# Attention of two transformer layers on eight cores: scores and maxima by row groups, another order in the head, and products with v of 33 columns

## The chip, the cores and the metric

One Trainium2 chip. The kernel runs on its 8 cores, each with four of the 32 sequences (two pairs), and the cores exchange nothing. The metric is the device time in microseconds of the slowest core. Lower is better.

## The reference, cut to what matters

x is [32, 128, 512], the condition is [32, 1024]. Two layers follow each other, H = 16 heads of 32. All is float32.

```python
# layer 0: linear attention
xn = layernorm(x); q, k, v = xn @ Wq + bq, xn @ Wk + bk, xn @ Wv + bv
k = where(mask, -inf, k); v = where(mask, 0, v)
q = softmax(q, over the 32 of a head); k = softmax(k, over the tokens)
y = q @ (k^T v)                                  # per head
# layer 1: softmax attention
att = einsum('bnhl,bmhl->bnmh', q, k) + (1 - mask) * -1e6
y = einsum('bnmh,bmhl->bnhl', softmax(att, over m), v * mask)
# both layers
scale, shift = split(silu(cond) @ emb_W + emb_b)
x = x + silu(layernorm(y) * (1 + scale) + shift) @ out_W + out_b
```

## The kernel before, in words

A unit u is one pair of sequences in one layer: units 0 and 1 are layer 0, units 2 and 3 are layer 1 (pairs p = 0, 1). s is the sequence in the pair, c one of C = 4 chunks of 128 features (4 heads). For accuracy most products are split: an operand is an upper part of fp32r (`w_hi`, `xT_hi`, `u_hi`) and a remainder (`w_lo`, ...), and a product is hi*hi + hi*lo + lo*hi. The engines' programs are written out by hand, in order, and meet in counting semaphores.

SyncE's queue streams 32 pieces of 512 KB (weights and the condition's matrices) into a ring of four slots `raw`; a piece is issued when the one four places earlier has been used. In the same queue stand, for each pair of layer 1, `spread_k` and `spread_q`: DMAs that copy K and Q of each head j of a chunk into block-diagonal tiles `k_wide` and `q_wide`, so that one product over 128 rows gives the scores of four heads in 512 columns. spread_k(0) stands ahead of the stream pieces 26 to 29, spread_q(0) ahead of the last two.

GpSimd clears these tiles (`clear_wide`, L407), lowers most weights (`lower`, L402: remainder = raw - upper), does square roots (`root`, `y_root`), adds biases (`bias_res`, L388) and masks v. ScalarE casts upper parts (`upper`, L497), half of each transposed x (`x_scale`, `x_upper`), exponentials (`expose`, L591).

VectorE's head: memsets, `x_stats(0)`, `x_norm(0)` (L1079), KW's first lowering (`lower_weight`, L1106), `x_scale`, `x_parts(0)` (cast at L1095), `rows_parts(1)` (L1302), `offsets()` (L1295: two operations on one row each that turn the mask of layer 1 into score offsets), the lowering of QW, `rows_parts(0)`, then the softmaxes. TensorE's head: `keep_warm` (L692), `turn_x(0)`, `k0` (by_columns L736, L741: 256 columns; 12 products and one row of biases for each of four blocks), `q0` (by_rows L715, L717: 512 columns), embedding (`embed`, L860, four column groups), `v_rows`, and so on.

Layer 1's attention for a pair: `rough(p, n)` for eight chunks n = 4s + c: the offset row (L908) and Q_hi times k_wide (L910), 512 columns, in bank (n + 2) % 4; VectorE's `maxima` takes the negative maximum of each head (L1178), `turn_max` transposes all 32 (L916), `split_shift` makes two bf16 rows of each (L1185, L1187). `scores(p, n)`: three fp32r products with q_wide (L928) and four bf16 products that add the shift (L932), in bank n % 4. `expose` is exp with the result in `prob`. `times_v(p, n)`: four f32 products (L953), one for each head, whose moving operand is v of that head with a column of ones (33 columns) and those of two heads more (WIDE = 3, 99 columns); the 66 extra columns are overwritten by the next product. The order is scores(n), times_v(n - 2). Behind it come `y_read_out`, `y_norm`, `turn_y`, `z_form`, tanh, `u_form`, `u_lower`, and `out_rows` (L839, L844).

## Time and profile before

| | |
|---|---|
| three timed runs | 202.46, 203.15, 203.9 us; median 203.15 |
| profiled execution | span 201.1 us (core 2, the slowest; cores 196.7 to 201.1); its own device time is not listed apart, so the runs' median stands for it, 2.05 us over the span |
| TensorE busy | 176.5 us, 88% of the span |
| VectorE, ScalarE, GpSimd busy | 141.8, 64.5, 74.6 us |
| DMA | 23.35 MB, mean 116 GB/s |

A busy TensorE (PE) is one with at least one product under way; PEld is its weight load, which overlaps. DVE is VectorE, ACT ScalarE, POOL GpSimd, SP SyncE, and a q behind an engine's name is its queue of instructions. L12 is line 12 of the kernel before. An f32 product is recorded as two MATMULs (two passes). "Idle before" is the time for which the engine had nothing under way, with what ended it.

### The profile page before, as it was taken

Reading aid. Unit: us, or ns where it says so; the run is one execution under the profiler, and the core shown is the slowest. Engines: PE = TensorE matmul, PEld = TensorE weight load, DVE = VectorE, ACT = ScalarE, POOL = GpSimd, SP = SyncE. Lnnn points to the kernel's source line nnn. Section 1 sums busy time; section 2 is a strip of 40 time slices with the busy share of each in tenths; the row PEclk is TensorE's granted clock in tenths of the full one; section 3 lists DMA queues with packets and bytes.
Section 4 is the critical chain, followed back from the end, with each engine's and each line's share of the span. In section 5 each row is a group of like instructions: output and inputs, shape, how many; then the busy total and the mean of one; then the engine's idle time right before and its main releaser. Section 6 shows DMA issues by size and latency. Waiting matters only on the chain.

```text
span 201.1 us, 3529 instructions; the slowest of 8 cores (196.7 to 201.1 us)
## 1 busy us (share of the span) xinstructions
PE 176.5 (88%) x1128; PEld 145.8 (72%) x1128; DVE 141.8 (71%) x280; ACT 64.5 (32%) x104; POOL 74.6 (37%) x73
## 2 busy tenths in 40 slices
PE   6647809999997888869989799999999999999993
PEld 6647707766896666768949467678999787788971
DVE  4489998896598999877795539842657897223771
ACT  0292141116425137364124100355322410334440
POOL 2259775490091823919890201104614020201100
PEclk9996976999999999999999999999999999999999
DMA  4999056326884060231458995000005093100002
GB/s 98 284 318 337 23 183 236 108 100 209 259 259 114 7 205 1 68 140 46 166 108 226 256 195 161 0 3 0 0 3 104 11 173 83 52 3 0 0 0 104
DMA packets 12331, 23.35 MB, mean 116 GB/s; under 512 B 1173, under 2 KB 7317, under 8 KB 12186
## 3 DMA queue, kind: packets, MB, share of 16 engines
q1 hardware_dynamic: 12024, 23.09, 40.4%
q8 instruction: 9, 0.15, 0.3%
q10 hardware_dynamic: 290, 0.05, 0.2%
q14 instruction: 8, 0.07, 0.1%
HBM read 18.94 MB, written 1.05 MB: 99 GB/s over the span
## 4 chain that ended last, share of the span: by engine, by line
PE 57%; DVE 24%; issue 8%; DMA 6%; POOL 1%; ACT 1%; DVEq 1%; SPq 0%; POOLq 0%; ACTq 0%
PE bank_y L839 4%; PE bank_y L953 4%; DMA raw<-stream 4%; PE bank_t L953 4%; PE bank_t L860 4%; DVE rows_raw L1295 3%; PE bank_a L928 3%; PE bank_a L736 3%; PE bank_a L715 3%; PE bank_b L928 3%; PE bank_b L715 3%; DMA res<-x 3%; DVE yz L1216 2%; DVE xt L1079 2%; PE bank_b L736 2%
## 5 line engine op out<-in xcount | busy, mean ns | idle before, releaser
L402 POOL TENSOR_TENSOR w_lo<-raw,w_hi 128x1024 fp32r<-128x1024 f32 x13 | 32.0, 2477 | 27.5 <-ACT w_hi L497 27.5
L736 PE MATMUL bank_a<-xT_hi,w_hi 128*128 128x256 f32 x64 | 17.2, 300 | 2.8 <-DVE xT_hi L1095 2.8
L497 ACT CAST w_hi<-raw 128x1024 fp32r<-128x1024 f32 x16 | 16.1, 1043 | 7.7 <-PE bank_a L757 4.7
L412 POOL TENSOR_TENSOR v<-v,cols_sb 128x512 f32<-128x512 f32 x4 | 4.5, 1117 | 33.9 <-DVE v L1148 33.9
L736 PE MATMUL bank_a<-xT_hi,w_lo 128*128 128x256 f32 x64 | 16.8, 293 | 0.0
L736 PEld LDWEIGHTS bank_a<-xT_hi,w_hi 128*128 128x128 f32 x64 | 12.7, 199 | 3.1 <-issue 3.1
L692 PE MATMUL bank_a<-ident 128*128 128x128 f32 x80 | 11.9, 318 | 1.9 <-POOL ident L421 1.9
L692 PEld LDWEIGHTS bank_a<-ident 128*128 128x128 f32 x80 | 11.5, 233 | 1.9 <-issue 1.9
L736 PEld LDWEIGHTS bank_a<-xT_hi,w_lo 128*128 128x128 f32 x64 | 12.8, 200 | 0.0
L1216 DVE TENSOR_SCALAR yz<-yz,y_moments,y_rstd 128x512 f32<-128x512 f32 x8 | 10.0, 1248 | 3.6 <-POOL y_rstd L379 3.6
L715 PE MATMUL bank_b<-w_hi,xT_hi 128*128 128x512 f32 x16 | 7.5, 470 | 5.5 <-DVE bias_rows L1302 5.5
L376 POOL TENSOR_TENSOR y_rstd<-y_moments,eps 128x1 f32<-128x1 f32 x8 | 1.9, 239 | 25.6 <-DVE y_moments L1212 25.6
L741 PE MATMUL bank_a<-xT_lo,w_hi 128*128 128x256 f32 x64 | 11.0, 296 | 0.0
L591 ACT ACTIVATE prob<-bank_a,score_off 128x512 f32<-128x512 f32 x8 | 5.5, 688 | 15.9 <-PE bank_a L932 15.7
L1226 DVE TENSOR_SCALAR yz<-bank_y,film 128x128 f32<-128x128 f32 x28 | 9.5, 399 | 1.1 <-PE bank_y L825 1.1
L1201 DVE RECIPROCAL y_sum<-bank_y 128x16 f32<-128x16 f32 (+1 forms) x5 | 1.2, 233 | 12.6 <-PE bank_y L953 12.6
L715 PE MATMUL bank_a<-w_hi,xT_hi 128*128 128x512 f32 x24 | 9.7, 403 | 0.0
L388 POOL TENSOR_TENSOR res<-res,wide_rows 128x1024 f32<-128x1024 f32 x4 | 9.7, 2429 | 0.0
L741 PEld LDWEIGHTS bank_a<-xT_lo,w_hi 128*128 128x128 f32 x64 | 9.4, 203 | 0.3 <-issue 0.2
L860 PE MATMUL bank_t<-raw,cond_pad 128*32 128x512 f32 x64 | 8.3, 603 | 1.3 <-DMA raw<-stream 1.3
L715 PE MATMUL bank_a<-w_lo,xT_hi 128*128 128x512 f32 x24 | 9.4, 392 | 0.0
L715 PEld LDWEIGHTS bank_b<-w_hi,xT_hi 128*128 128x128 f32 x16 | 3.5, 221 | 7.1 <-issue 6.5
(189 smaller groups left out, 477.9 us busy)
## 6 DMA issues: line engine op xcount, KB each, us to landing
raw<-stream SPq DMA_DIRECT2D x32, 512.0 KB, 5.4
q_wide<-qT SPq DMA_DIRECT2D x8, 256.0 KB, 6.5
res<-x SPq DMA_DIRECT2D x2, 512.0 KB, 8.5
wide_rows<-wide SPq DMA_DIRECT2D x1, 1024.0 KB, 14.2
k_wide<-kT SPq DMA_DIRECT2D x8, 128.0 KB, 2.8
out<-res SPq DMA_DIRECT2D x4, 256.0 KB, 2.1
cols_sb<-cols ACTq DMA_DIRECT2D x1, 46.0 KB, 8.7
mask_cols_sb<-mask_cols ACTq DMA_DIRECT2D x1, 2.0 KB, 5.7
```

Source lines behind the costliest of these rows:

```text
L388: nc.gpsimd.tensor_tensor(out=res[:, pair(u)], in0=res[:, pair(u)], in1=wide[:, n:n + 1, :].broadcast_to([P, 2, D]), op=ALU.add).then_inc( ...
L402: nc.gpsimd.tensor_tensor(out=w_lo[:, m, 2 * h:2 * h + 2].rearrange("p c d -> p (c d)"), in0=raw[:, slot_of(i)], in1=w_hi[:, m, 2 * h:2 * ...
L497: nc.scalar.copy(w_hi[:, m, 2 * h:2 * h + 2].rearrange("p c d -> p (c d)"), raw[:, slot_of(i)]).then_inc(w_upper, 1)
L692: nc.tensor.matmul(bank_a[:, 1, 0:P], ident[:], ident[:], start=True, stop=True)
L715: nc.tensor.matmul(out, lhs_hi(c, s), w[:, m, c, :], start=(c == 0 and w is w_hi), stop=False)
L736: nc.tensor.matmul(out, w[:, m, c, f * P:(f + 1) * P], xT_hi[:, c].rearrange("p s t -> p (s t)"), start=(c == 0 and w is w_hi), stop=False)
L741: last = nc.tensor.matmul(out, w_hi[:, m, c, f * P:(f + 1) * P], xT_lo[:, c].rearrange("p s t -> p (s t)"), start=False, stop=(stop and c ...
L860: last = nc.tensor.matmul(bank_t[tile * DH:(tile + 1) * DH, 0], cond_pad[:, k + j, :], raw[:, slot_of(pieces[j]), h * D:(h + 1) * D], star ...
L928: nc.tensor.matmul(bank, kT[:, ks, c, s, :], q_wide[:, qs, c, s].rearrange("p h t -> p (h t)"), start=(k == 0), stop=False)
L953: last = nc.tensor.matmul(bank[:, c // 2, k * V1:(k + WIDE) * V1], prob[:, n % 4, h, :], v1[:, s, c * HC + h:c * HC + h + WIDE, :].rearran ...
L1216: nc.vector.tensor_scalar(yz[:, s], yz[:, s], y_moments[:, s, 0:1], y_rstd[:, s:s + 1], ALU.subtract, ALU.mult).then_inc(y_normed, 1)
L1226: last = nc.vector.tensor_scalar(z[:, s, c], z_bank(u, s, c), film[:, layer(u), 0, c, n:n + 1], film[:, layer(u), 1, c, n:n + 1], ALU.mult ...
```

## The change

Scores and maxima are computed by row groups: head j of each chunk stands on partitions 32j to 32j + 31 of kT and qT already, and a product over these 32 rows writes into bank j. The tiles k_wide and q_wide, their clears on GpSimd and their DMAs go. One `rough(p, s)` is 4 products of 512 columns for the offsets and 16 of 128 columns; one `scores(p, s)` is 48 fp32r and 16 bf16 products of 128 columns; both take all four banks and signal once. `expose` and `times_v` go by head j instead of chunk. The maxima of a sequence are read in four operations; a copy and a split on 128 partitions replace the split on 32. The score offsets come from an input of their own, `mask_off`, loaded to all partitions behind stream piece 7, and are formed in `offset_rows()` after `masks()`; the small tiles that select rows are made in `picks_by_quad()` before x arrives.

In the head x of pair 0 comes in two DMAs; ScalarE runs a tanh on a constant before its first cast; the second half of KW is lowered by VectorE instead of GpSimd; k0's products with w_lo come last in each block; GpSimd's memsets of attn and v1 come before its first root; the order of VectorE's head is another. WIDE is 1, so a product with v moves 33 columns.

The diff, cut to its core; "..." marks what is left out, and removed functions that stand in full above are cut to their first line. The removed orders of waits in `offsets()`, the sizes of some tiles and the lists of semaphores are not shown.

```diff
 HC = H // C
 V1 = DH + 1
-WIDE = 3
+WIDE = 1
 EC = E // P
...
 SEQS = B // CORES
   + [("w", 1, OW, h) for h in range(2)])
 PLACE = {piece: i for i, piece in enumerate(PIECES)}
-ON_VECTOR = [PLACE["w", 0, KW, 0], PLACE["w", 0, QW, 0], PLACE["w", 0, QW, 1]]
+ON_VECTOR = [PLACE["w", 0, m, h] for m in (KW, QW) for h in range(2)]
 UPPERS = [i for i, x in enumerate(PIECES) if x[0] == "w"]
 ON_POOL = [i for i, x in enumerate(PIECES) if x[0] == "w" and i not in ON_VECTOR]
...
 def v_bank(u, s):
 return bank_t[:, 1] if layer(u) == 1 and s == 1 else bank_a[:, s]
-max_bank = bank_b[0:2 * H, 0, 0:P]
+max_bank = bank_b[:, 0, 0:P]
...
         piece_used(sp, i - RING)
     sp.dma_start(raw[:, slot_of(i)], stream[i]).then_inc(ring_in[slot_of(i)], 16)
-def spread_k(p):
...
 def store(u):
...
         sp.dma_start(out_dram[pair(u)][:, s], res[:, pair(u), s]).then_inc(stored, 16)
-sp.dma_start(res[:, 0], x_dram[0]).then_inc(x_in[0], 16)
+sp.dma_start(res[:, 0, 0], x_dram[0][:, 0]).then_inc(x_in[0], 16)
+sp.dma_start(res[:, 0, 1], x_dram[0][:, 1]).then_inc(x_second_in, 16)
 load(0)
...
 sp.wait_ge(rows_cleared, 1)
 sp.dma_start(res[:, 1], x_dram[1]).then_inc(x_in[1], 16)
...
              wide_dram.rearrange("(a n) d -> a (n d)", a=1).broadcast_to([P, 4 * D])).then_inc(wide_in, 16)
-all_embedding = PLACE["e", 1, EC - 1] + 1
-for i in range(RING, all_embedding - RING):
+for i in range(RING, RING + 4):
     load(i)
-spread_k(0)
-for i in range(all_embedding - RING, all_embedding):
+sp.dma_start(off_raw[:], mask_off_dram.broadcast_to([P, SEQS * T])).then_inc(off_in, 16)
+for i in range(RING + 4, len(PIECES)):
     load(i)
-spread_q(0)
-for i in range(all_embedding, len(PIECES)):
-    load(i)
-spread_k(1)
-spread_q(1)
 store(2)
...
 sp.wait_ge(stored, 16 * SEQS)
...
 nc.gpsimd.memset(row_is_lo[:], -1.0).then_inc(zeroed, 1)
...
 nc.gpsimd.memset(pick_q[:].bitcast(F32), 0.0).then_inc(picks_cleared, 1)
-nc.gpsimd.memset(pick_off[:].bitcast(F32), 0.0).then_inc(picks_cleared, 1)
-pool.wait_ge(consts_done, 2)
-root(0)
-lower(0, KW, 1)
+nc.gpsimd.memset(shift_q[:], 0.0).then_inc(shift_cleared, 1)
 nc.gpsimd.memset(attn[:], 0.0).then_inc(attn_cleared, 1)
...
 pool.wait_ge(attn_cleared, 1 + HC)
-clear_wide(k_wide[:])
-clear_wide(q_wide[:, 1, 0:2])
-clear_wide(q_wide[:, 1, 2:4])
+nc.gpsimd.memset(v1[:], 1.0).then_inc(v_cleared, 1)
+pool.wait_ge(consts_done, 2)
+root(0)
 lower(0, VW, 0)
...
 root(1)
 root(2)
 lower(1, QW, 1)
-pool.wait_ge(rows_done, 2)
-pool.wait_ge(mask_rows_done, 1)
-pool.wait_ge(counted, 1)
 lower(1, VW, 0)
 lower(1, VW, 1)
-clear_wide(q_wide[:, 0, 0:2])
-pool.wait_ge(y_done, 2 * PAIRS)
-nc.gpsimd.memset(v1[:], 1.0).then_inc(v_cleared, 1)
 y_root(1, 0)
 y_root(1, 1)
-clear_wide(q_wide[:, 0, 2:4])
 bias_res(2)
 v_mask(0, 0)
...
 act.dma_start(cols[:], cols_dram).then_inc(cols_in, 16)
+act.wait_ge(consts_done, 2)
+nc.scalar.activation(warm_act[:], eps[:, 0:1], ACT.Tanh)
 upper(0, KW, 0)
...
 rows_upper(1)
+rows_upper(0)
 upper(0, QW, 0)
 upper(0, QW, 1)
-rows_upper(0)
 nc.scalar.activation(cond_t[:], cols[:, COND:NCOLS], ACT.Tanh, scale=0.5).then_inc(cond_tanh_done, 1)
...
 upper(0, VW, 1)
 copy_embedding(1)
...
 x_upper(3)
-for n in range(2 * C):
-    expose(0, n)
-    if n == C:
-        upper(1, OW, 0)
-    if n == C + 2:
-        upper(1, OW, 1)
+for j in range(HC):
+    expose(0, 0, j)
+upper(1, OW, 0)
+upper(1, OW, 1)
+for j in range(HC):
+    expose(0, 1, j)
 k_upper(1, 0)
 k_upper(1, 1)
 tanh(2, 1)
...
 u_upper(2, 1)
-for n in range(2 * C):
-    expose(1, n)
+for s in range(2):
+    for j in range(HC):
+        expose(1, s, j)
 for s in range(2):
     z_second(s)
...
         pe.wait_ge(xhi_a, first_of + 1)
...
     for c in range(C):
-        for w in (w_hi, w_lo):
-            nc.tensor.matmul(out, w[:, m, c, f * P:(f + 1) * P], xT_hi[:, c].rearrange("p s t -> p (s t)"),
-                             start=(c == 0 and w is w_hi), stop=False)
+        nc.tensor.matmul(out, w_hi[:, m, c, f * P:(f + 1) * P], xT_hi[:, c].rearrange("p s t -> p (s t)"),
+                         start=(c == 0), stop=False)
     if first_of is not None:
...
     for c in range(C):
-        last = nc.tensor.matmul(out, w_hi[:, m, c, f * P:(f + 1) * P], xT_lo[:, c].rearrange("p s t -> p (s t)"),
+        nc.tensor.matmul(out, w_hi[:, m, c, f * P:(f + 1) * P], xT_lo[:, c].rearrange("p s t -> p (s t)"),
+                         start=False, stop=False)
+    if first_of == 0:
+        weights_ready(pe, 0, KW)
+    for c in range(C):
+        last = nc.tensor.matmul(out, w_lo[:, m, c, f * P:(f + 1) * P], xT_hi[:, c].rearrange("p s t -> p (s t)"),
                                 start=False, stop=(stop and c == C - 1))
     return out, last
...
         _, last = by_columns(bank_b, QW, f, True)
     last.then_inc(q_done, 1)
-def rough(p, n):
-    s, c, bank = n // C, n % C, chunk_bank[(n + 2) % 4]
-    if n == 0:
-        pe.wait_ge(k_spread_in, 64 * (p + 1))
-    if n < 2:
-        pe.wait_ge(qlo_done, C * p + 2 * n + 2)
+def head(j):
+    return slice(DH * j, DH * j + DH)
+def rough(p, s):
+    if s == 0:
         pe.wait_ge(qhi_done, C * (p + 1))
-    elif n < 4:
...
+        pe.wait_ge(qlo_done, C * (p + 1))
+        pe.wait_ge(klo_done, C * (p + 1))
+        pe.wait_ge(v_read, 2 * (PAIRS + p) + 1)
+        pe.wait_ge(off_rows_done, 2)
     else:
-        pe.wait_ge(max_done, 8 * p + n - 3)
+        pe.wait_ge(max_done, 8 * p + 4)
     t0 = (2 * p + s) * T
-    nc.tensor.matmul(bank, pick_off[:], rows[:, 0, t0:t0 + T].unsqueeze(1).broadcast_to([P, HC, T]),
-                     start=True, stop=False)
-    nc.tensor.matmul(bank, qT[:, 0, c, s, :], k_wide[:, c, s].rearrange("p h t -> p (h t)"),
-                     start=False, stop=True).then_inc(rough_done, 1)
+    for j in range(HC):
+        nc.tensor.matmul(chunk_bank[j], pick_off[head(j), :],
+                         off_rows[head(j), t0:t0 + T].unsqueeze(1).broadcast_to([DH, C, T]),
+                         start=True, stop=False)
+    for c in range(C):
+        for j in range(HC):
+            last = nc.tensor.matmul(chunk_bank[j][:, c * T:(c + 1) * T], qT[head(j), 0, c, s, :], kT[head(j), 0, c, s, :],
+                                    start=False, stop=(c == C - 1))
+    last.then_inc(rough_done, 1)
 def turn_max(p):
-    pe.wait_ge(max_done, 8 * (p + 1))
-    nc.tensor.transpose(max_bank, shift_q[:], ident[:]).then_inc(max_turned, 1)
-def scores(p, n):
-    s, c, bank = n // C, n % C, chunk_bank[n % 4]
-    if n == 0:
+    pe.wait_ge(max_copied, p + 1)
+    nc.tensor.transpose(max_bank, shift_q[:].rearrange("p j r -> p (j r)"), ident[:]).then_inc(max_turned, 1)
+def scores(p, s):
+    if s == 0:
         pe.wait_ge(shift_split, p + 1)
-        pe.wait_ge(q_spread_in, 64 * (p + 1))
...
+        pe.wait_ge(pick_done, 1)
+    else:
+        pe.wait_ge(exp_done, 8 * p + 4)
+    for c in range(C):
+        for k, (ks, qs) in enumerate(((0, 0), (0, 1), (1, 0))):
+            for j in range(HC):
+                nc.tensor.matmul(chunk_bank[j][:, c * T:(c + 1) * T], kT[head(j), ks, c, s, :], qT[head(j), qs, c, s, :],
+                                 start=(k == 0), stop=False)
+        r = s * C + c
+        for j in range(HC):
+            last = nc.tensor.matmul(chunk_bank[j][:, c * T:(c + 1) * T], pick[head(j), r:r + 1].broadcast_to([DH, T]),
+                                    shift_rows[head(j), :], start=False, stop=True)
     last.then_inc(score_done, 1)
-def times_v(p, n):
-    s, c = n // C, n % C
+def times_v(p, s, j):
     bank = (bank_y, bank_t)[s]
-    if n == 0:
+    if j == 0 and s == 0:
         pe.wait_ge(v_masked, 2 * p + 1)
...
             pe.wait_ge(out_read, 2 * (UNITS - 1))
-    if n == C:
+    if j == 0 and s == 1:
         pe.wait_ge(v_masked, 2 * p + 2)
         pe.wait_ge(y_read, 4 + 2 * p)
-    pe.wait_ge(exp_done, 8 * p + n + 1)
-    for h in range(HC):
-        k = (c % 2) * HC + h
-        last = nc.tensor.matmul(bank[:, c // 2, k * V1:(k + WIDE) * V1], prob[:, n % 4, h, :],
-                                v1[:, s, c * HC + h:c * HC + h + WIDE, :].rearrange("p h d -> p (h d)"),
+    pe.wait_ge(exp_done, 8 * p + 4 * s + j + 1)
+    wide_by = min(WIDE, HC - j)
+    for c in range(C):
+        k = (c % 2) * HC + j
+        last = nc.tensor.matmul(bank[:, c // 2, k * V1:(k + wide_by) * V1], prob[:, s, j, c, :],
+                                v1[:, s, c * HC + j:c * HC + j + wide_by, :].rearrange("p h d -> p (h d)"),
                                 start=True, stop=True)
     last.then_inc(pv_done, 1)
 out_rows(1, 0)
...
 embed(1, 6)
-for n in range(C):
-    rough(0, n)
+rough(0, 0)
 turn_embedding(1)
-for n in range(C, 2 * C):
-    rough(0, n)
 v_rows(2, 1)
+rough(0, 1)
+turn_x(3)
 turn_max(0)
-turn_x(3)
-for n in range(2 * C):
-    scores(0, n)
-    if n >= 2:
-        times_v(0, n - 2)
+scores(0, 0)
+for j in range(HC):
+    times_v(0, 0, j)
+scores(0, 1)
 k1(1, 0)
-times_v(0, 2 * C - 2)
-times_v(0, 2 * C - 1)
+for j in range(HC):
+    times_v(0, 1, j)
 k1(1, 1)
...
 v_rows(3, 0)
-for n in range(C):
-    rough(1, n)
+rough(1, 0)
 out_rows(2, 0)
-for n in range(C, 2 * C):
-    rough(1, n)
+rough(1, 1)
 out_rows(2, 1)
+v_rows(3, 1)
 turn_max(1)
-v_rows(3, 1)
-for n in range(2 * C):
-    scores(1, n)
-    if n >= 2:
-        times_v(1, n - 2)
+scores(1, 0)
+for j in range(HC):
+    times_v(1, 0, j)
+scores(1, 1)
+for j in range(HC):
+    times_v(1, 1, j)
 turn_y(3, 0)
-times_v(1, 2 * C - 2)
-times_v(1, 2 * C - 1)
 keep_warm(WARM_TAIL)
...
 out_rows(3, 0)
...
     else:
...
     for s in range(2):
+        if (u, s) == (0, 1):
+            dve.wait_ge(x_second_in, 16)
         nc.vector.bn_stats(stats[:, s, :], res[:, pair(u), s, :]).then_inc(stats_done, 1)
...
     nc.vector.memset(idle[:], 0.0)
...
 def q_lower(p, h):
     part_lower(p, qT, bank_b, QKB, h, qhi_done, qlo_done)
-def maxima(p, n):
+def maxima(p, s):
     need(dve, max_turned, p)
-    dve.wait_ge(rough_done, 8 * p + n + 1)
-    nc.vector.tensor_reduce(shift_q[:, n * HC:(n + 1) * HC],
-                            chunk_bank[(n + 2) % 4].rearrange("p (h t) -> p h t", h=HC),
-                            AX.X, ALU.max, negate=True).then_inc(max_done, 1)
+    if p == 0:
+        dve.wait_ge(shift_cleared, 1)
+    dve.wait_ge(rough_done, 2 * p + s + 1)
+    for j in range(HC):
+        nc.vector.tensor_reduce(shift_q[:, j, s * C:(s + 1) * C],
+                                chunk_bank[j].rearrange("p (c t) -> p c t", c=C),
+                                AX.X, ALU.max, negate=True).then_inc(max_done, 1)
+    if s == 1:
+        dve.wait_ge(max_done, 8 * (p + 1))
+        nc.vector.tensor_copy(shift_q[:, :, 2 * C:4 * C], shift_q[:, :, 0:2 * C]).then_inc(max_copied, 1)
 def split_shift(p):
-    need(dve, score_done, 8 * p)
+    need(dve, score_done, 2 * p)
     dve.wait_ge(max_turned, p + 1)
-    nc.vector.tensor_copy(shift_rows[0:2 * H, :], max_bank).then_inc(picked, 1)
+    nc.vector.tensor_copy(shift_hi[:], max_bank).then_inc(picked, 1)
     dve.wait_ge(picked, p + 1)
-    nc.vector.tensor_tensor(out=shift_rows[2 * H:4 * H, :], in0=max_bank, in1=shift_rows[0:2 * H, :],
-                            op=ALU.subtract).then_inc(shift_split, 1)
+    nc.vector.scalar_tensor_tensor(out=shift_rows[:], in0=shift_hi[:], scalar=shift_is_lo[:], in1=max_bank,
+                                   op0=ALU.mult, op1=ALU.add).then_inc(shift_split, 1)
+def picks_by_quad():
+    dve.wait_ge(ident_done, 1)
+    link(nc.vector.tensor_reduce(in_quad[:], ident[:].rearrange("p (j r) -> p r j", j=HC), AX.X, ALU.add))
+    link(nc.vector.tensor_scalar(off_is_lo[:], in_quad[:, 1:2], -1.0, None, ALU.mult))
+    link(nc.vector.tensor_reduce(shift_is_lo[:], in_quad[:, 2 * C:4 * C], AX.X, ALU.add, negate=True))
+    nc.vector.tensor_tensor(out=pick_off[:], in0=in_quad[:, 0:1].broadcast_to([P, P]),
+                            in1=in_quad[:, 1:2].broadcast_to([P, P]), op=ALU.add).then_inc(off_rows_done, 1)
+    nc.vector.tensor_tensor(out=pick[:], in0=in_quad[:, 0:2 * C], in1=in_quad[:, 2 * C:4 * C],
+                            op=ALU.add).then_inc(pick_done, 1)
+def offset_rows():
+    dve.wait_ge(off_in, 16)
+    link(nc.vector.tensor_scalar(off_raw[:], off_raw[:], 1.0, SCORE_OFF, ALU.subtract, ALU.mult))
+    link(nc.vector.tensor_copy(off_hi[:], off_raw[:]))
+    nc.vector.scalar_tensor_tensor(out=off_rows[:], in0=off_hi[:].bitcast(F32), scalar=off_is_lo[:], in1=off_raw[:],
+                                   op0=ALU.mult, op1=ALU.add).then_inc(off_rows_done, 1)
 def y_read_out(u, s, part=0):
...
 nc.vector.memset(rows_raw[:], 0.0).then_inc(rows_cleared, 1)
...
 dve.wait_ge(rows_cleared, 2)
-dve.wait_ge(picks_cleared, 2)
+dve.wait_ge(picks_cleared, 1)
 dve.wait_ge(zeroed, 3)
...
 nc.vector.memset(pick_q[0:33].bitcast(F32), 1.0).then_inc(picks_cleared, 1)
-nc.vector.memset(pick_off[64:97].bitcast(F32), 1.0).then_inc(picks_cleared, 1)
+picks_by_quad()
 x_stats(0)
...
 nc.vector.tensor_scalar(valid[:], mask_cols[:], 1.0, None, ALU.not_equal).then_inc(valid_done, 1)
 dve.wait_ge(cols_in, 16)
...
 x_parts(0)
+lower_weight(KW, 1)
 rows_parts(1)
-offsets()
+rows_parts(0)
 lower_weight(QW, 0)
 lower_weight(QW, 1)
-rows_parts(0)
+silu_of_condition()
 k_shift(0, 0)
 x_stats(1)
-silu_of_condition()
 k_shift(0, 1)
...
 k_sums(0, 0)
 k_sums(0, 1)
...
 masks()
+offset_rows()
 dve.wait_ge(wide_in, 16)
...
 v_read_out(0, 1)
 u_lower(1, 0)
...
 v_read_out(2, 0)
-nc.vector.tensor_tensor(out=pick[:], in0=ident[:, 0:2 * H], in1=ident[:, 2 * H:4 * H], op=ALU.add).then_inc(pick_done, 1)
-nc.vector.memset(shift_rows[:], 0.0).then_inc(pick_done, 1)
 out_add(1, 0)
...
 x_stats(3)
-for n in range(C):
-    maxima(0, n)
+maxima(0, 0)
 read_embedding(1)
 x_norm(3)
-for n in range(C, 2 * C):
-    maxima(0, n)
-dve.wait_ge(pick_done, 2)
+v_read_out(2, 1)
+maxima(0, 1)
 split_shift(0)
-v_read_out(2, 1)
 x_scale(3)
...
 x_parts(3)
 u_form(2, 1)
...
 u_lower(2, 1)
-for n in range(2 * C):
-    maxima(1, n)
+maxima(1, 0)
 out_add(2, 0)
+maxima(1, 1)
+out_add(2, 1)
+v_read_out(3, 1)
 split_shift(1)
-v_read_out(3, 1)
-out_add(2, 1)
 y_read_out(3, 0, 0)
 y_read_out(3, 0, 1)
...
```

## Rows read from the trace of the kernel before

**Rows 1.** Chain of waits, in order of time: start us, us, what.
```profile
17.94 6.04 DVE rows_raw L1295
...
29.73 3.75 PE bank_b L715 x8
...
35.99 2.02 PE bank_b L715 x8
...
132.56 0.92 PE bank_y L953 x8
...
142.89 0.97 PE bank_a L736 x8
```
**Rows 2.** Timeline of VectorE: start us, us, engine, line, operation, shapes, count.
```profile
13.65 2.40 DVE L1095 CAST xT_hi<-xt 128x512 fp32r<-128x512 f32 x1
...
48.17 0.43 DVE L1095 CAST xT_hi<-xt 128x512 fp32r<-128x512 f32 x1
```
**Rows 3.** Timeline of GpSimd in the head.
```profile
20.14 3.56 POOL L407 MEMSET q_wide<- 128x2048 f32 x2
```
**Rows 4.** Timeline of TensorE in the first 60 us, idle time before in brackets.
```profile
16.20 0.36 PE L736 MATMUL bank_a<-xT_hi,w_hi 128*128 128x256 f32 x1 [2.80 <-DVE xT_hi L1095]
...
29.73 0.77 PE L715 MATMUL bank_b<-w_hi,xT_hi 128*128 128x512 f32 x1 [5.45 <-DVE bias_rows L1302]
...
53.02 0.36 PE L736 MATMUL bank_a<-xT_hi,w_hi 128*128 128x256 f32 x1
```
**Rows 5.** TensorE by windows: stretch, PE busy (instructions), granted clock, DMA share, GB/s.
```profile
17.00:18.00 1.00, 1.00 (x7) 0.54 0.91 270
```
**Rows 6.** Timeline of ScalarE in the head.
```profile
8.97 1.28 ACT L497 ACT_TABLE_LOAD   x1 [8.97 <-DMA raw<-stream]
```
**Rows 7.** Timeline of TensorE, 100 to 120 us.
```profile
112.58 1.06 PE L860 MATMUL bank_t<-raw,cond_pad 128*32 128x512 f32 x8 [1.27 <-DMA raw<-stream]
113.57 0.50 PE L839 MATMUL bank_y<-w_hi,u_hi 128*128 128x512 f32 x1
113.91 0.40 PE L839 MATMUL bank_y<-w_lo,u_hi 128*128 128x512 f32 x1
```
**Rows 8.** The page's costliest groups: busy us, mean ns of one, idle before.
```profile
L388 POOL TENSOR_TENSOR res<-res,wide_rows 128x1024 f32<-128x1024 f32 x4 | 9.7, 2429 | 0.0
```
**Rows 9.** Timeline of TensorE's weight loads around 39 us.
```profile
39.11 0.19 PEld L715 LDWEIGHTS bank_a<-w_hi,xT_hi 128*128 128x128 f32 x1
39.22 0.19 PEld L715 LDWEIGHTS bank_a<-w_lo,xT_hi 128*128 128x128 f32 x1
```
**Rows 10.** Timeline of TensorE in the attention of both pairs, and the last turn_y.
```profile
129.41 0.93 PE L928 MATMUL bank_a<-q_wide,kT 128*128 128x512 f32 x3 [0.25 <-issue]
130.18 0.40 PE L932 MATMUL bank_a<-shift_rows,pick 128*128 128x128 bf16 x4
...
172.24 0.87 PE L928 MATMUL bank_a<-q_wide,kT 128*128 128x512 f32 x3
...
191.49 0.63 PE L825 MATMUL bank_y<-ident,yz 128*128 128x128 f32 x4
```
**Rows 11.** TensorE's groups by form: count, busy us, mean ns of one.
```profile
L860 PE MATMUL bank_t<-raw,cond_pad 128*32 128x512 f32 x64 | 8.3, 603 | 1.3 <-DMA raw<-stream 1.3
...
L932 PE MATMUL bank_a<-shift_rows,pick 128*128 128x128 bf16 x32 | 3.2, 222 | 0.0
```
**Rows 12.** Timeline of VectorE: the last maxima and the split of pair 0.
```profile
126.55 1.27 DVE L1178 TENSOR_REDUCE shift_q<-bank_a 128x4 f32<-128x512 f32 x2
128.34 0.28 DVE L1185 CAST shift_rows<-bank_b 32x128 bf16<-32x128 f32 x1 [0.52 <-PE bank_b L916]
```
**Rows 13.** Timeline of VectorE: z_form(3, 0).
```profile
186.22 0.73 DVE L1226 TENSOR_SCALAR yz<-bank_y,film 128x128 f32<-128x128 f32 x2 [0.91 <-PE bank_y L825]
```
**Rows 14.** Timeline of TensorE on core 1, behind a wait.
```profile
86.12 1.38 PE L701 MATMUL bank_b<-ident,xt 128*128 128x128 f32 x8 [2.33 <-DVE xt L1079]
87.30 3.31 PE L804 MATMUL bank_y<-kx,v 128*128 128x128 f32 x16
```

112 lines of the change are left out of this document (39 added, 73 removed).

## The prediction

> **What bounds the kernel now.** I read the cores first, then the chain that ended last, then the timelines of the engines along it. The profiled execution spans 201.1 us on core 2; the three timed runs have the median 203.15, so some 2.05 us lie around the span, and I take them as unchanged.
>
> The head is bound by VectorE, not TensorE. The chain of waits stands on two VectorE operations of one row each, `rows_raw` at L1295 (6.04 us for the first, a 1x512 operation), and behind them on `bias_rows` L1302; only then does q0(0,0) start, at 29.73 [rows 1]. These durations are not VectorE's own work. The cast of xT_hi takes 2.40 us at 13.65 and 0.43 at 48.17 [rows 2]; in the slow case GpSimd is busy. The first L1295 operation ends at 23.98, just behind GpSimd's two clears of q_wide (20.14 to 23.70) [rows 3], which follow that of k_wide. So GpSimd's clears hold VectorE, which holds TensorE. TensorE waits 2.80 us before k0 and 5.45 us before q0 [rows 4], and pays again: its granted clock is 0.54 between 17 and 18 us, the 1.2 instead of the 2.4 GHz level [rows 5], and eight products of q0(0,0) take 3.75 us where those of q0(0,1) take 2.02 [rows 1]. ScalarE starts its first cast after a table load of 1.28 us at 8.97 [rows 6].
>
> From 88 us on TensorE is the chain almost without a gap, so there a saved TensorE time counts, unless VectorE's chain is late next. Between 100 and 120 us it waits 1.27 us for a stream piece [rows 7].
>
> **The change, part by part.**
>
> *Head.* x comes in two halves, so the first bn_stats (0.65 us) runs before the second lands: x_norm ends some 0.65 us earlier, at 10.2. The table load goes beside the wait for DMA: the two casts of KW end near 11 instead of 12.3. GpSimd's KW lowering goes to VectorE and its clears leave (two halves of q_wide, 3.56, and k_wide, as large as both together), so the xT_hi cast costs 0.43. Then k0 starts at about 13.4 (turn_x to 11.5, two x_scale to 12.6, cast 0.43, ScalarE's two x_upper steps to 13.3) instead of 16.20. VectorE afterwards: xT_lo 2 x 0.61 to 14.4, KW lowering 1.22 to 15.6, rows_parts 2 x 0.7 to 17.0, QW lowering 2 x 1.2 to 19.3. TensorE's first block of k0 is thus spread to 16.5; the other three take 13 products each at 0.12 (eight in 0.97 at 142.89 [rows 1]), 4.7 us. I add 1.5 us for one low clock stretch of the kind seen at 17 us: k0 ends at 22.7, QW has been lowered by then, and q0(0,0) starts at 22.7 instead of 29.73, 7.0 us earlier. It then runs as q0(0,1) does: 3.75 - 2.02 on its first eight products and 0.4 on the other five, 2.1 more. V's lowering on GpSimd ends at about 24 (casts at 18 and 20, two of 2.45), needed at 29.9. The embedding pieces 6 and 7 are issued at 18.2 and 19.3, land 5.4 us later and are needed at 25.8. What the change adds here is hidden: picks_by_quad (five small operations, together below 1.5 us) lies in VectorE's 2.39 us wait for x, offset_rows (three operations on 128x512, 0.4 to 0.7 each) in the wait for k times v, over 2 us. If that cover went, they would cost 1.8. **Head: -9.1**, between -8 and -11. It reaches k0(1,0), at 53.02 before [rows 4], and all after it moves along.
>
> *Middle.* The spreads leave SP's queue, where four DMAs of k_wide stood ahead of stream pieces 26 to 29: the 1.27 us wait goes. But GpSimd without the q_wide clear starts bias_res (2.43 us, against half of the 3.56 for a clear [rows 3, 8]) right as y_norm(1,1) starts on VectorE, and holds it until its end, 0.6 us later than the clear did. **-1.3 + 0.6 = -0.7.**
>
> *Products with v.* A product is two passes of 99 columns; eight passes take 0.92 us, 0.115 a pass [rows 1]. Each pass has a load of 128x128 f32 in front of it. Weight loads follow each other at 0.11 us at the fastest [rows 9]. So the load sets the pass, and 33 for 99 columns gives **0**; below, if the load were not the bound, it would give at most two thirds of the 14.7 us that the 16 groups take; above, see the clock.
>
> *Scores.* Before, a chunk is three products of 512 columns (0.24 each) and four of bf16 (0.06 each: four last 0.40 us, one 222 ns): 0.96 [rows 10, 11], and eight chunks a pair. After, a chunk is 12 f32r and 4 bf16 products on 32 rows and 128 columns, four at a time in different row groups and banks. No row shows row groups. Bounds: fully side by side, 3 x 0.12 + 0.06 = 0.42; one behind the other at the load pitch, 12 x 0.11 + 4 x 0.06 = 1.56; at the bf16 pitch, 16 x 0.06 = 0.96. The nearest row is the embedding, whose four column groups run side by side: 64 passes of 603 ns took 8.3 us, 130 ns each [rows 11]; of a pass some 162 ns are latency (a bf16 product lasts 222 ns and the next starts after 60), so 441/130 = 3.4 run side by side. With that: 0.45 a chunk, **1.8 for a scores(p, s)**, and 0.8 for a rough(p, s) (four of 0.23, sixteen of 0.11).
>
> The Trainium skill speaks against this: "TensorE: Matmul & The Clock Gate", section on LDWEIGHTS, has a load of 32x128 cost as much as one of 128x128, which by serial loads gives the 1.56 above. The same page's section on row and column tiling reports 3.07 times for four row tiles of 512 columns. No run of before shows either. The skill's "TensorEngine Tiling (Array Packing)", Key Properties, says that a change of tiling mode drains TensorE; the trace agrees in kind, by the 0.1 us of the next sentence.
>
> Behind the embedding's column groups the second product starts 0.34 us after the first instead of 0.23 [rows 7], so I charge each of 16 changes between full rows and row groups 0.1: **+1.6**.
>
> *Order, pair 0.* turn_max needs all maxima: VectorE now does 4 + 4 of them at 0.6 around x_norm, v_read_out(2,1) (0.6 more ahead of the split) and a copy (0.2), and that chain, not TensorE, sets the start of scores(0,0): it ended at 129.0 before [rows 12] and would end 0.7 later. So what rough saves is idle time, about 3 us of it just before the scores. Then 1.8 scores, 0.8 until the first exponential (all four banks are signalled at once), 3.7 times_v, 1.8, 0.8, 2.9 k1, 3.7, 2.9 = 18.4 against 21.0. **+0.7 - 2.6 = -1.9.**
>
> *Order, pair 1.* From the end of v_rows(3,0) to scores(1,0) it was 12.5 us almost without a gap (16 products of rough and 36 of out_rows and v_rows at 0.23, and the transpose). Now rough(1,0) waits for v_read_out (1.1), rough(1,1) for four maxima (1.5), and the split stands behind v_read_out(3,1) behind v_rows (1.5): 13.9. From scores(1,0) (172.24) to the end it was 28.8 [rows 10]. Now scores and v products take 12.4, turn_y(3,0) is no longer ahead of the last products, and VectorE's z_form to the last turn_y takes 5.3 as before (186.22 to 191.49) [rows 10, 13], then 9.6: 28.2. **+1.4 - 0.6 = +0.8.**
>
> Sum with the high clock: -9.1 - 0.7 + 1.6 - 1.9 + 0.8 = -9.3, or 193.8.
>
> *Clock.* A wait of 2.33 us on core 1 brings the 1.2 GHz level, and the 16 passes behind it take 3.31 us [rows 14] where sixteen at 0.115 take 1.9: 1.4 us a fall. Before, nothing from 88 us on is that thin. Now there are 3 us of idle before scores(0,0), and four blocks of 0.8 idle and 3.7 us of passes that move 33 columns, a quarter or less of the pass. No row shows how such a block counts. Bounds: no fall, 0; all v products at half clock, +14.7. I take two falls on the slowest core: **+2.8**. Forecast **196.6**.
>
> **Rivals.**
> R1, the clock holds: 193.8. For it: TensorE issues without a gap in these blocks. Against: the idle before the scores.
> R2, row tiles start no faster than the bf16 products, 0.06: scores(p, s) are 3.84, four times 2.04 more: 202.0. For it: it is the shortest start-to-start of products in the trace.
> R3, the slower side: the weight loads of row groups do not overlap, 0.11 each. Place: scores and rough; 6.2 and 2.7. Pair 0 then loses 9.5, pair 1 12.0: -9.8 + 1.6 + 21.5 = +13.3, 216.5. It decides from 0.58 us a chunk more than I took (16 chunks of that are the 9.3 us of the sum). Against: the column groups' overlap.
> R4, the thin products keep the clock low for themselves: 193.8 + 14.7 = 208.5.
> That the head gains nothing because the stream is late is possible for about 1 us (pieces 6 and 7), not for 9.
>
> **How the numbers follow.** Forecast with one to three falls 0.40, R1 0.25, R2 0.12, R3 0.12, R4 0.11. A measurement of this kernel tells about 1%, 2 us. Faster by more than that (below 201.1): forecast, R1 and a quarter of R2, 0.68; within: 0.11; slower: 0.21. The likeliest's own range is 192 to 200. The 8-in-10 range takes R1, forecast, R2 and half of R4: 190 to 208.
>
> **What would show it.** Head right: q0(0,0) starts at 21 to 24 us, no VectorE operation of the head over 1.3 us, k0(1,0) near 44. Row tiles: a scores block of 64 products in 1.7 to 2.0 us; 3.8 is R2, over 6 R3. v products: eight passes still 0.92 us; less would refute the load bound. Order: 2 to 3 us of idle before scores(0,0) behind VectorE's split, 0.8 before each block of v. Clock: granted 0.5 inside or just behind the v blocks; none is R1. It is wrong if k0(1,0) starts later than 48, or if a scores block takes over 3 us.

## The result and the profile after

The changed kernel takes 220.93 us (219.75 to 228.03) where the kernel before takes 203.19 in the same session: a ratio of 1.085, 95% interval 1.080 to 1.090. Slower, by far more than the 1% that can be told; the forecast was 196.6 with a range up to 208. The profiled execution spans 219.9 us on core 0 (214.6 to 219.9 over the cores), where it was 201.1 on core 2. In some executions of any kernel here the cores of one die have a lower clock and take some per cent longer: the medians are over all executions, the ratios and the differences told below leave these out, and of the traces read those of e9 and e10 come from such executions.

In rows of the changed kernel and of each run, L12 is line 12 of that run's own kernel, so the same operation has another line than before.

The second part of the profile's page (40 slices of the span, granted clock in tenths) shows most of it at a glance:

```profile
PEclk9988999999999979996999585557999998555599
```

Two stretches stand at 5, slices 25 to 27 (132 to 148 us) and 35 to 38 (187 to 209 us), and a short one, slice 23, lies ahead of the first. Over the whole span the mean granted clock is 0.859 on core 0, where it was 0.975 on core 2 before: with two levels, 1.0 and 0.5, that is an estimated 62 us at the low level for 10, idle time included. By windows on core 0 (stretch, PE busy (instructions), granted clock, DMA share, GB/s):

```profile
120.00:125.00 5.00, 3.54 (x8) 0.55 0.00 0
125.00:130.00 5.00, 3.98 (x33) 0.77 0.00 0
130.00:135.00 5.00, 2.89 (x53) 0.57 0.01 3
135.00:150.00 15.00, 12.90 (x127) 0.50 0.00 1
...
115.00:150.00 35.00, 26.89 (x246) 0.63 0.01 5
```

Before, the clock of core 2 from 115 to 150 us:

```profile
115.00:150.00 35.00, 34.71 (x234) 1.00 0.26 56
```

TensorE was busy 34.71 of 35 us at 2.4 GHz, with a quarter of the DMA engines' time in use for k_wide, q_wide and the stream. After, it is idle 2 us of 5 in places and then works at the 1.2 GHz level.

The timeline of TensorE on core 0, answering to rows 4, 7, 1 and 10 (start, us, form, count, idle time before in brackets):

```profile
13.58 0.71 PE L700 MATMUL bank_a<-xT_hi,w_hi 128*128 128x256 f32 x4 [1.38 <-ACT xT_hi L475]
...
22.27 0.39 PE L678 MATMUL bank_b<-w_hi,xT_hi 128*128 128x512 f32 x1
...
26.16 1.07 PE L827 MATMUL bank_t<-raw,cond_pad 128*32 128x512 f32 x8 [0.75 <-DMA raw<-stream]
...
45.54 0.72 PE L700 MATMUL bank_a<-xT_hi,w_hi 128*128 128x256 f32 x4
...
86.72 0.71 PE L705 MATMUL bank_a<-xT_lo,w_hi 128*128 128x256 f32 x4 [2.17 <-DVE xT_lo L1065]
...
99.39 0.63 PE L792 MATMUL bank_y<-ident,yz 128*128 128x128 f32 x4 [2.01 <-DVE yz L1206]
99.94 3.62 PE L827 MATMUL bank_t<-raw,cond_pad 128*32 128x512 f32 x16
103.49 0.74 PE L700 MATMUL bank_b<-xT_hi,w_hi 128*128 128x256 f32 x4
...
121.46 0.76 PE L678 MATMUL bank_t<-w_hi,xT_hi 128*128 128x512 f32 x1 [2.82 <-DVE emb L1248]
...
132.56 0.47 PE L897 MATMUL bank_a<-qT,kT 32*128 32x128 f32 x2 [1.10 <-DVE shift_rows L1158]
136.85 7.01 PE L922 MATMUL bank_y<-v,prob 128*128 128x33 f32 x32 [0.94 <-ACT prob L554]
...
152.55 3.65 PE L922 MATMUL bank_t<-v,prob 128*128 128x33 f32 x32
156.04 0.72 PE L700 MATMUL bank_a<-xT_hi,w_hi 128*128 128x256 f32 x4
...
183.14 0.33 PE L897 MATMUL bank_a<-qT,kT 32*128 32x128 f32 x2 [1.74 <-DVE shift_rows L1158]
185.94 7.01 PE L922 MATMUL bank_y<-v,prob 128*128 128x33 f32 x32 [0.93 <-ACT prob L554]
197.18 7.01 PE L922 MATMUL bank_t<-v,prob 128*128 128x33 f32 x32 [0.95 <-ACT prob L554]
...
210.54 0.60 PE L792 MATMUL bank_y<-ident,yz 128*128 128x128 f32 x4
```

Two marks of before that stand in no group yet, q1(0,1) and k1(1,1) on core 2:

```profile
105.42 0.39 PE L736 MATMUL bank_b<-xT_hi,w_hi 128*128 128x256 f32 x1
...
147.32 0.36 PE L736 MATMUL bank_a<-xT_hi,w_hi 128*128 128x256 f32 x1
```

With rows 4 and 10 they make a ledger of where the time went (start of each mark; the last column is the change since the mark above):

```
mark                  before   after    after - before   since last mark
k0(1,0)               53.02    45.54        -7.5             -7.5
q1(0,1)              105.42   103.49        -1.9             +5.6
scores(0,0)          129.41   132.56        +3.2             +5.1
k1(1,1)              147.32   156.04        +8.7             +5.6
scores(1,0)          172.24   183.14       +10.9             +2.2
last turn_y          191.49   210.54       +19.1             +8.2
end of the span      201.1    219.9        +18.8             -0.3
```

The head gained 7.5 us of the 9.1 forecast; the middle gave 5.6 of them back; from q1(0,1) to the last turn_y, with the attention of both pairs in it, 21 us more were lost. A group of 32 passes of v takes 7.01 us in three of four cases and 3.65 in the fourth: the same instructions at the two levels of the clock.

### The profile page after: what moved, and what is told of

Its sections match the earlier page's. It is cut to its first block, busy times and chain, and to the rows that moved or that the text cites. A ratio compares the mean times of both kernels' runs of the same rounds, so it can differ in the third digit from the quotient of the medians.

```text
span 219.9 us, 3864 instructions; the slowest of 8 cores (214.6 to 219.9 us)
## 1 busy us (share of the span) xinstructions
PE 186.6 (85%) x1320; PEld 159.9 (73%) x1320; DVE 137.5 (63%) x286; ACT 63.6 (29%) x105; POOL 60.7 (28%) x67
## 4 chain that ended last, share of the span: by engine, by line
PE 50%; DVE 22%; DMA 11%; issue 9%; ACT 3%; POOL 2%; DVEq 1%; SPq 0%; POOLq 0%; ACTq 0%
DMA raw<-stream 11%; PE bank_y L922 6%; PE bank_t L922 5%; PE bank_a L897 4%; PE bank_t L827 3%; DVE shift_q L1146 3%; PE bank_y L806 3%; PE bank_a L678 3%; PE bank_a L655 3%; PE bank_t L678 3%; POOL w_lo L381 2%; PE bank_a L705 2%; PE bank_a L710 1%; PE bank_a L700 1%; PE bank_b L700 1%
## 5 line engine op out<-in xcount | busy, mean ns | idle before, releaser
L381 POOL TENSOR_TENSOR w_lo<-raw,w_hi 128x1024 fp32r<-128x1024 f32 x12 | 29.0, 2433 | 38.0 <-ACT w_hi L461 38.0
L922 PE MATMUL bank_y<-v,prob 128*128 128x33 f32 x64 | 14.0, 402 | 1.9 <-ACT prob L554 1.9
L922 PEld LDWEIGHTS bank_y<-v,prob 128*128 128x128 f32 x64 | 13.8, 332 | 2.1 <-issue 2.1
L700 PE MATMUL bank_a<-xT_hi,w_hi 128*128 128x256 f32 x64 | 11.8, 310 | 2.5 <-ACT xT_hi L475 1.4
L897 PE MATMUL bank_a<-qT,kT 32*128 32x128 f32 x96 | 11.4, 389 | 2.8 <-DVE shift_rows L1158 2.8
L897 PEld LDWEIGHTS bank_a<-qT,kT 32*128 32x128 f32 x96 | 10.8, 294 | 3.6 <-issue 3.4
L700 PEld LDWEIGHTS bank_a<-xT_hi,w_hi 128*128 128x128 f32 x64 | 9.7, 211 | 2.9 <-issue 2.9
L922 PE MATMUL bank_t<-v,prob 128*128 128x33 f32 x64 | 10.7, 338 | 0.9 <-ACT prob L554 0.9
L897 PE MATMUL bank_b<-qT,kT 32*128 32x128 f32 x96 | 11.4, 390 | 0.0
L922 PEld LDWEIGHTS bank_t<-v,prob 128*128 128x128 f32 x64 | 10.6, 262 | 1.1 <-issue 1.1
```

The lines of the kernel that those rows point to most:

```text
L381: nc.gpsimd.tensor_tensor(out=w_lo[:, m, 2 * h:2 * h + 2].rearrange("p c d -> p (c d)"), in0=raw[:, slot_of(i)], in1=w_hi[:, m, 2 * h:2 * ...
L700: nc.tensor.matmul(out, w_hi[:, m, c, f * P:(f + 1) * P], xT_hi[:, c].rearrange("p s t -> p (s t)"), start=(c == 0), stop=False)
L897: nc.tensor.matmul(chunk_bank[j][:, c * T:(c + 1) * T], kT[head(j), ks, c, s, :], qT[head(j), qs, c, s, :], start=(k == 0), stop=False)
L922: last = nc.tensor.matmul(bank[:, c // 2, k * V1:(k + wide_by) * V1], prob[:, s, j, c, :], v1[:, s, c * HC + j:c * HC + j + wide_by, :].re ...
```

## The experiments

Three theories for the attention: A, passes of 33 columns take the clock down by themselves; B, the idle time ahead of the scores does, and the passes leave it there; C, a stretch of narrow passes with no wide product in it does, whether TensorE idles or not. For the middle and the head: VectorE is held by GpSimd's long operations.

**e1, wide passes in the new order.**

```diff
-WIDE = 1
+WIDE = 3
```

> The changed kernel with 99 moving columns again in the products with v (66 and 33 for the last two heads of a group of four, as the columns behind them are taken). Theory A, thin passes hold TensorE at 1.2 GHz: the clock is 2.4 GHz in most of 136 to 155 us and 185 to 205 us, a group of 32 passes takes 3.7 instead of 7.0 us, scores(p, s) about 1.7 instead of 3.1, and the time falls from 221 to 203 to 206. Theory B, the idle time ahead of the scores and of each group is what lowers the clock: the groups of 32 passes stay at 7 us and the time stays within 3 us of 221. If the columns cost time of their own, the four passes of three heads would take over 0.115 us each.

Measured: 222.34 us, ratio 1.089 (1.079 to 1.098). Core 0, the fastest of the profiled execution at 205.8 us: the first chunk of scores(0,0), still at 2.4 GHz, then the products with v:

```profile
126.12 0.33 PE L897 MATMUL bank_a<-qT,kT 32*128 32x128 f32 x2 [1.11 <-DVE shift_rows L1158]
...
126.25 0.31 PE L897 MATMUL bank_a<-qT,kT 32*128 32x128 f32 x2
...
126.37 0.30 PE L897 MATMUL bank_a<-qT,kT 32*128 32x128 f32 x2
...
126.48 0.26 PE L901 MATMUL bank_a<-shift_rows,pick 32*128 32x128 bf16 x2
...
126.53 0.33 PE L897 MATMUL bank_a<-qT,kT 32*128 32x128 f32 x2
...
129.09 7.01 PE L922 MATMUL bank_y<-v,prob 128*128 128x99 f32 x32 [0.94 <-ACT prob L554]
```

Passes of 33 to 99 columns take the same 7.01 us. In pair 0 all cores have the low clock, so A is not the whole cause. But in pair 1 three of eight (0, 1, 6) get the full clock back inside the first group of v, which takes 5.36 us there, and keep it in the second (3.73 us). With 33 columns none of the 24 cores of the changed kernel, e3 and e7 does that; each second group of pair 1 takes 7.0 us there. So the columns count for something. They cost no time of their own: the load sets the pass, as forecast.

**e2, thin passes in the old order.** Run with the kernel before:

```diff
-WIDE = 3
+WIDE = 1
```

> The kernel before with 33 instead of 99 moving columns in the products with v, nothing else. The products with v lie between scores of 512 columns here. Theory A (thin passes by themselves bring the low clock): eight passes go from 0.92 to 1.6 to 1.8 us in a good part of the sixteen groups, and the time rises from 203.2 to 208 or more. Theory B (idle time, or long stretches with nothing but thin passes, are needed): eight passes stay near 0.92 us and the time within 1.5 us of 203.2; then the load of 128x128 is the bound of a pass, as the prediction had it.

Measured: 203.5 us, ratio 1.000 (0.995 to 1.004). On core 0:

```profile
115.00:150.00 35.00, 34.72 (x254) 1.00 0.15 42
```

Between scores of 512 columns, thin passes neither cost nor gain, and the clock is untouched. A is refuted for the old order: thin passes do not take the clock down wherever they stand.

**e3, the reduction of the embedding first; e4, that and 99 columns.**

```diff
+read_embedding(1)
 maxima(0, 0)
-read_embedding(1)
```

> The changed kernel with the reduction of the embedding (two VectorE operations) ahead of maxima(0,0) instead of behind. v_rows(2,1) on TensorE waits for it (2.82 us idle at 118.6) and runs its first eight products at 1.2 GHz behind that. Expected: that idle time falls below 1 us, v_rows(2,1) takes 2.8 instead of 5.4 us, scores(0,0) starts some 3 to 4.5 us earlier than 132.6. Theory B (idle time is what lowers the clock) has the scores and products with v of pair 0 at 2.4 GHz for a part at least, the time 212 to 216. Theory A (thin passes) has them at 7.0 us for 32 passes as before, and the time at 216 to 218.

> Both: 99 moving columns and the reduction of the embedding first. Theory A: 199 to 203, 2.4 GHz through nearly all of the attention. Theory B: 212 to 216, as with the order alone.

Measured: e3 220.05 us (1.078, 1.069 to 1.086), e4 217.26 (1.067, 1.058 to 1.075). In e3 the wait falls from 2.82 to 0.54 us and v_rows(2,1) runs at 2.4 GHz, so that part did what was expected. But then, on core 0:

```profile
126.60 0.30 PE L885 MATMUL bank_b<-ident,shift_q 128*128 128x128 f32 x1 [2.02 <-DVE shift_q L1151]
...
132.30 7.01 PE L922 MATMUL bank_y<-v,prob 128*128 128x33 f32 x32 [0.94 <-ACT prob L554]
```

The idle time of 2.02 and 1.11 us ahead of the scores was still there, the clock fell, and most of the 4.5 us by which the scores began earlier did not reach the end: e3 takes 1.6 us less than the changed kernel, and the intervals of the two ratios overlap. e4 came out above both theories' numbers, nearest to B's. Passes of 99 columns brought the clock back inside the first group of v of pair 1 on two of eight cores (1 and 2, 5.36 us), inside the second on one (core 7, 5.42 us), and not on the slowest.

**e5, the idle time filled.** Thin passes again, e3's order, and products that nobody reads:

```diff
+def fill(products):
+    for _ in range(products):
+        nc.tensor.matmul(bank_t[:, 0], w_hi[:, KW, 0, 0:P], w_hi[:, KW, 0, :], start=True, stop=True)
...
+fill(8)
 turn_max(0)
+fill(4)
 scores(0, 0)
+fill(4)
...
```

(and 4 ahead of each rough(1, s), 7 ahead of scores(1,0), 4 behind it.)

> The changed kernel with the embedding's reduction first (as in e3), and with products of 512 columns that nobody reads in TensorE's idle time: 8 ahead of turn_max(0), 4 ahead of scores(0,0), 4 ahead of the first products with v of each pair, 4 ahead of rough(1,0) and rough(1,1), 7 ahead of scores(1,0), at 0.23 us each. Moving columns stay 33. Theory B (idle time takes the clock down, and the passes that follow leave it there): with the idle time filled, the scores and products with v run at 2.4 GHz (32 passes 3.7 us, scores 1.7 us) and the time is 198 to 204. Theory C (a stretch of narrow passes without a wide product in it, scores in row groups and 32 passes of 33 columns, takes the clock down by itself, filled or not): the clock falls inside the products with v, the groups cost 5 to 7 us still, and the time stays at 214 to 222.

Measured: 209.45 us, ratio 1.028 (1.022 to 1.033): some 10 us less than e3, with 35 useless products (8.1 us at 0.23 each) put in, most of them into time that was idle, and between the two forecasts. These products are wide themselves, so the run does not tell less idle time from more wide work; the two together were a good part of the cause. Another part is seen on core 1 (timeline, then windows):

```profile
120.29 1.17 PE L660 MATMUL bank_t<-w_hi 128*128 128x512 f32 x4
...
123.43 1.19 PE L660 MATMUL bank_t<-w_hi 128*128 128x512 f32 x4
124.45 3.94 PE L927 MATMUL bank_y<-v,prob 128*128 128x33 f32 x32
```

```profile
126.00:127.00 1.00, 1.00 (x11) 1.00 0.00 0
127.00:128.00 1.00, 1.00 (x11) 0.90 0.07 16
128.00:129.00 1.00, 1.00 (x14) 0.50 0.00 0
```

TensorE is busy in every one of these microseconds, and the clock falls inside the group of v, with no wait ahead of it. On the other cores it falls in the group or in scores(0,1) behind it. B does not explain that; C does, and so does A for a stretch of nothing but narrow passes.

**e6, also 99 columns, and GpSimd held back.** **e7, the changed kernel with that GpSimd part alone:**

```diff
+pool.wait_ge(xlo_done, 2 * PAIRS + 2)
 lower(1, VW, 0)
...
+pool.wait_ge(y_normed, 2 * PAIRS)
 bias_res(2)
```

> As e5, with 99 moving columns, and with GpSimd holding back two of its operations until VectorE's are done: the lowering of V's weights of the second layer until xT_lo(2), bias_res(2) until y_norm(1,1). Theory B: 193 to 199 (the waits of 2.17 us before k1(0,0) and 2.01 us before turn_y(1,1) fall to below 1). Theory C with passes of 99 columns counted as full work: the same. If the clock still falls inside the products with v, neither idle time nor the columns moved is what counts, and the time is above 208.

> The changed kernel, and GpSimd waits with the lowering of V's weights of the second layer until xT_lo(2) is done, and with bias_res(2) until y_norm(1,1) is done. If GpSimd's large operations are what stretches those VectorE operations (2.85 and 2.49 us where 0.69 and 0.55 is usual), both fall to 0.7, the waits before k1(0,0) and turn_y(1,1) go from 2.17 and 2.01 to below 0.9, no low clock follows there (16 embedding passes 1.9 instead of 3.6 us), and q1(0,1) starts 3 to 5.5 us earlier than at 103.5. The attention stays at 1.2 GHz, and the time falls from 221 to 216 to 218. If something else stretches them, nothing moves.

Measured: e7 217.68 us (1.069, 1.064 to 1.075), about 3 us less than the changed kernel. VectorE on core 0 of the changed kernel, then on core 7, the slowest, of e7:

```profile
83.73 2.85 DVE L1065 TENSOR_TENSOR xT_lo<-xt,xT_hi 128x512 fp32r<-128x512 f32 x1
...
96.75 2.49 DVE L1206 TENSOR_SCALAR yz<-yz,y_moments,y_rstd 128x512 f32<-128x512 f32 x1 [0.85 <-POOL y_rstd L358]
```

```profile
83.24 0.69 DVE L1067 TENSOR_TENSOR xT_lo<-xt,xT_hi 128x512 fp32r<-128x512 f32 x1
...
94.10 0.55 DVE L1208 TENSOR_SCALAR yz<-yz,y_moments,y_rstd 128x512 f32<-128x512 f32 x1 [0.84 <-POOL y_rstd L358]
```

Beside them, in the changed kernel, GpSimd had:

```profile
83.63 5.19 POOL L381 TENSOR_TENSOR w_lo<-raw,w_hi 128x1024 fp32r<-128x1024 f32 x2 [4.88 <-ACT w_hi L461]
...
96.61 2.35 POOL L367 TENSOR_TENSOR res<-res,wide_rows 128x1024 f32<-128x1024 f32 x1
```

The same two operations of the same sizes go from 2.85 to 0.69 and from 2.49 to 0.55 us when these two wait. The waits of 2.17 and 2.01 us ahead of k1 and turn_y(1,1) fall to 0.49 and below what the view shows, and the sixteen embedding passes take 1.92 instead of 3.62 us. q1(0,1) starts at 97.20 on that core, 6.3 us before core 0 of the changed kernel; about half of it reaches the end. e6 took 200.35 us against 203.29 (no interval), just above the 193 to 199 expected: the mean granted clock of its cores from 120 to 150 us is 0.94 to 1.00, from 170 to 200 still 0.78 to 0.98.

e6 also tests the columns in a stretch without idle time. Core 7, its slowest, has the same products in the same order as core 1 of e5, but 99 columns in most passes of v:

```profile
125.00 3.71 PE L929 MATMUL bank_y<-v,prob 128*128 128x99 f32 x32
...
127.00:128.00 1.00, 1.00 (x12) 1.00 0.00 0
128.00:129.00 1.00, 1.00 (x19) 1.00 0.07 16
```

The clock holds through the group and through scores(0,1). So it does on all eight cores, and three of them (0, 6, 7) lose it only at the wait of 1.15 to 1.16 us ahead of k1(1,0); in e5 all eight had lost it before that wait. The only other difference is GpSimd's, and that alone leaves the clock of 120 to 150 us at 0.61 to 0.72 (e7; 0.56 to 0.67 in the changed kernel). So with the idle time filled the columns decide, in pair 0: passes of 33 lose the clock, passes of 99 keep it.

**e8, the head's clears elsewhere, in the kernel before.**

```diff
-clear_wide(k_wide[:])
-clear_wide(q_wide[:, 1, 0:2])
-clear_wide(q_wide[:, 1, 2:4])
 lower(0, VW, 0)
...
 lower(1, KW, 1)
+clear_wide(k_wide[:])
...
 lower(1, QW, 1)
+clear_wide(q_wide[:, 1, 0:2])
+clear_wide(q_wide[:, 1, 2:4])
```

> The kernel before with GpSimd's clears of k_wide and of half of q_wide taken out of the head, k_wide's put ahead of k_scale(1,0), q_wide's behind the lowering of Q's weights of the second layer. If they are what holds VectorE in the head (the cast of xT_hi 2.40 and rows_raw 6.04 us), these fall to 0.43 and below 1, q0(0,0) starts at 23 to 26 instead of 29.7, and the time falls by 3 to 6.5 us to 197 to 200, less what the clears hold up in their new places. If the head waits for the stream or for GpSimd's lowering of KW anyway, q0(0,0) starts at 28 or later and the time stays within 1 us of 203.2.

Measured: 202.79 us, ratio 0.998 (0.994 to 1.002). No change in the time, yet the head did change. VectorE on core 0:

```profile
12.60 2.40 DVE L1095 CAST xT_hi<-xt 128x512 fp32r<-128x512 f32 x1
...
16.88 0.87 DVE L1295 TENSOR_SCALAR rows_raw<-rows_raw 1x512 f32<-1x512 f32 x2
...
77.20 6.43 DVE L1079 TENSOR_SCALAR xt<-res,moments,rstd 128x512 f32<-128x512 f32 x2 [0.42 <-POOL rstd L371]
```

The two operations on one row take 0.87 us together, where 6.04 stood in the chain [rows 1], and v times K starts 5.4 us earlier than on the same core before (43.66 for 49.05). At 77 us GpSimd's lowering of QW and the clear of q_wide behind it hold x_norm(2) for 6.43 us, and TensorE waits 5.79 us for it. The gain went to the same kind of hold in another place. (The cast stays at 2.40; in e12, where GpSimd's lowering of KW has gone too, it takes 0.43.)

**e9, wide products inside the groups.** e5, and:

```diff
 for j in range(HC):
     times_v(0, 0, j)
+    fill(2)
```

(the same in pair 1; in times_v(p, 1) three behind two of the four, or two behind three of the four, into a free bank of the scores.)

> e5 (33 columns, embedding's reduction first, idle time filled), and 28 more products of 512 columns inside the groups of narrow passes: two behind each eight passes of times_v(p, 0, j), three behind j = 1 and 2 of times_v(0, 1, j), two behind the first three of times_v(1, 1, j); 6.4 us of work that nobody reads. Theory C (a stretch of narrow passes with no wide product in it takes the clock down, 3 to 6 us after its start in e5): the clock stays at 2.4 GHz through both pairs but perhaps for scores(p, 1), eight passes 0.92 us all through; e5 lost 7 to 13 us a core to low clock, so the time falls from 209.4 to 201 to 206 although 6.4 us of work come on top. If the 512-column products do not help (the row groups of scores take the clock down, or the time since the last long stretch of full work does), the falls stay and the time is 213 to 217.

Measured: 211.4 us, ratio 1.043 (1.038 to 1.048), between the two forecasts. The clock tells more than the time. Core 0 of e5, then core 0 of e9:

```profile
120.00:150.00 30.00, 28.34 (x303) 0.89 0.01 2
170.00:200.00 30.00, 28.79 (x258) 0.72 0.03 10
```

```profile
120.00:150.00 30.00, 28.49 (x318) 1.00 0.01 2
170.00:200.00 30.00, 28.92 (x264) 0.77 0.01 5
```

From 120 to 150 us all eight cores are at 1.00, where they were at 0.77 to 0.89 in e5, with scores and passes of v unchanged. From 170 to 200 five of eight are at 0.99 or 1.00 and three at 0.77 (in e5 all were at 0.72 to 0.83). So wide products between the narrow passes keep the clock, on all cores in pair 0 of this execution; in pair 1 not always. The three cores (0, 1, 6) lose it at the wait of 0.94 to 0.95 us ahead of the last group of v; why the others, with the same wait, do not is open. In other executions of e9 cores have a mean clock down to 0.934 (0.950 is the lowest here), so more falls occur than this trace shows. Since the slowest core counts, and the added work cost its 6.4 us, the time did not fall. Core 4, at 0.99 in that stretch, took 199.3 us with 63 useless products of 0.23 us in it (14.5 us).

**e10, needed wide products there instead.**

```diff
 scores(0, 0)
-fill(4)
+v_rows(2, 1)
```

(and v_rows(3,1) behind scores(1,0), with the orders of VectorE and ScalarE changed to fit; on e6.)

> e6 (99 columns, idle time filled, GpSimd held back) with v_rows(2,1) and v_rows(3,1), twelve products of 512 columns that the kernel needs anyway, put between scores(p, 0) and times_v(p, 0) in place of the four filling products there, and VectorE's and ScalarE's orders changed to fit. Theory C: real wide work between the scores and the products with v keeps the clock up for longer and takes the place of 0.9 us of filling and of the exponentials' wait; pair 0 starts its scores about 1 us earlier (v_rows(2,1) no longer stands ahead, VectorE's reductions set the start), pair 1 2 to 2.8 us earlier. Time 200.35 down to 196 to 199. If turn_max only becomes idle by the 2.8 us taken from ahead of it (VectorE's chain of maxima sets the start of the scores), nothing is gained: 199.5 to 202.

Measured: 200.72 us, ratio 0.984 (0.980 to 0.989); no gain over e6. On core 4, the slowest, rough(0,1) now waits 2.94 us for VectorE's maxima where v_rows(2,1) used to stand, which is the second case of the expectation.

**e11, the old attention, and nobody holds VectorE.** e8, and:

```diff
+pool.wait_ge(x_normed, 2 * PAIRS + 2)
 clear_wide(q_wide[:, 1, 0:2])
 clear_wide(q_wide[:, 1, 2:4])
...
+pool.wait_ge(xlo_done, 2 * PAIRS + 2)
 lower(1, VW, 0)
...
+pool.wait_ge(y_normed, 2 * PAIRS)
 clear_wide(q_wide[:, 0, 2:4])
 bias_res(2)
```

> e8 (the kernel before with GpSimd's clears out of the head; q0(0,0) some 6 us earlier there, and x_norm(2) held for 6.43 us by the clear of q_wide in its new place), with three waits on GpSimd that keep its long operations off VectorE's: the clear of q_wide[:, 1] behind x_norm(2), the lowering of V's weights of the second layer behind xT_lo(2), the last clear and bias_res(2) behind y_norm(1,1). Scores and products with v are the old ones. If GpSimd's operations are what VectorE is held by, x_norm(2) takes 1.0 instead of 6.4 us, the 5 us of the head are kept, and the time is 195 to 198 against 203.2. If the old attention or its transfers of k_wide and q_wide eat what comes early, it stays above 200.

Measured: 195.1 us (194.89 to 195.18), ratio 0.962 (0.961 to 0.964): the best of all, 25 us below the changed kernel. x_norm(2) on core 4, the slowest, of e11:

```profile
77.12 2.94 DVE L1082 TENSOR_SCALAR xt<-res,moments,rstd 128x512 f32<-128x512 f32 x2 [0.43 <-POOL rstd L371]
```

2.94 and not 1.0 us: GpSimd's lowering of QW still stands beside it. The clock is 1.00 on all cores from 120 to 150 us.

**e12, most of the rest of the new head on top.** e11 with x in two halves, the early table load, KW's second half lowered on VectorE, K's products with w_lo last.

> e11 (old scores and products with v, GpSimd's long operations off VectorE's) with the rest of the changed kernel's head: x in two halves, the function table loaded early, the second half of K's weights lowered on VectorE behind xT_lo, K's products with w_lo last, the bias rows waited for only at the end of q0. In e11 q0(0,0) starts near 22.4, in the changed kernel at 22.3, although k0 starts 1.3 us earlier there. If the clears were the whole gain of the head, the time stays within 1 us of e11's 195.1 (194 to 196). If the earlier start of k0 counts, q0(0,0) starts at 21 to 21.5 and the time falls to 193 to 194. If the weights lowered on VectorE hold up what follows there, it rises to 196 to 197.

Measured: 197.38 us, ratio 0.972 (0.969 to 0.975), some 2 us more than e11. On core 4, the slowest in both, q0(0,0) does start earlier (21.45 for 22.52), but the first embedding products start at 27.35 for 27.41:

```profile
27.35 1.76 PE L871 MATMUL bank_t<-raw,cond_pad 128*32 128x512 f32 x8 [2.76 <-DVE cond_pad L1302]
```

They wait for VectorE's two small operations on the condition, 1.50 and 2.18 us beside GpSimd's lowering of V; the changed kernel does these two before that lowering, in 0.18 us each. So the earlier start was lost in the next hold, and the products behind the wait ran at 1.2 GHz (1.76 for 1.07 us). Later on this core TensorE waits 1.39 us for a stream piece ahead of the embedding at 107.44, which core 4 of e11 does not; the rest is open. Of the head's gain, moving the clears, with the three waits, is all that was shown to count.

## Why the prediction was wrong

*Head, -9.1: right in mechanism, 1.6 us too large.* q0(0,0) at 22.27 (said 22.7), no VectorE operation held ahead of it, k0(1,0) at 45.54, 7.5 us earlier. (Two operations of 128x4 in `masks()` take 1.92 and 2.24 us at 33.89 and 35.92, beside bias_res on GpSimd, against "no VectorE operation of the head over 1.3 us"; TensorE does not wait behind them.) The missing part is the stream: 0.75 us ahead of embed(0,0), and 1.14 ahead of embed(0,2). The prediction had weighed "about 1 us" and not put it in the sum.

*Middle, -0.7: wrong, +5.6.* The DMA wait, 1.27 us behind this stretch, is gone from core 0. That the spreads made it is not shown: in e7, which has none and reaches the same embedding at 104.38 on core 7, it is 1.29 us. And the sum charged 0.6 for bias_res and looked for no other collision. What came 7.5 us earlier on VectorE met GpSimd's other long operations: lower(1, VW) on xT_lo(2), which the new by_columns order needs second, not last (2.17 us of waiting), and bias_res on y_norm(1,1) (2.01), and behind that the embedding at 1.2 GHz (3.62 for 1.92). e7 takes these away. The rest of the ledger's 5.6 is a fall behind the wait of 2.33 us ahead of turn_x(2), which core 2 did not have before and core 1 had [rows 14].

*Scores, 1.8 us and 0.8 us: right at the full clock.* e1's rows have the first chunk from 126.12 to 126.53, 0.41 us, where 0.45 was forecast. R2 (0.96) and R3 (1.56) are out. Rough(0,0) took 0.97 in e3, up to the start of the next product, which is the 0.8 and most of the two changes of row group at 0.1 each; the +1.6 for sixteen such changes was tested nowhere else. Four row groups of 128 columns run fully side by side: a round of four starts every 0.12 us, as one pass of 128 columns alone does (eight transpositions take 1.07 us at 9.79). The Trainium skill, "TensorE: Matmul & The Clock Gate", section on LDWEIGHTS, has the load of 32 rows cost as much as one of 128; even so the loads of different row groups overlap here, as the spacing shows.

*Products with v, 0: right for the load.* e1 and e2 show it from both sides. What was missed is that the load's pace halves with the clock as well (0.22 instead of 0.11 us a pass).

*Order of pair 0, -1.9: wrong.* The step "that chain, not TensorE, sets the start" left out the embedding. `read_embedding(1)` stands behind maxima(0,0) on VectorE, and v_rows(2,1) waits for it: 2.82 us idle, then eight products in 3.75 instead of 2.0 us at 1.2 GHz. Between q1(0,1) and scores(0,0) the ledger has +5.1, where +0.7 for the chain and -1.3 for the DMA wait were said.

*Order of pair 1, +0.8: the waits right, the sum not.* Rough(1,0), rough(1,1) and scores(1,0) wait 1.19, 1.04 and 1.74 us where 1.1, 1.5 and 1.5 were said, and k1(1,1) to scores(1,0) made +2.2 where +1.4 was. For what follows, the terms 12.4, 5.3 and 9.6 make 27.3 and not 28.2: 0.9 us stand in the sum without a term.

*Clock, +2.8: the step that failed most.* The two falls of 1.4 us were priced by a row where full products of 128 columns, and then wider ones, follow at once [rows 14]. Here narrow passes followed: once down, the clock stayed down through two scores and one group of v in pair 0, into k1(1,0), and in pair 1 from the first group of v on through scores(1,1), the second group and the idle products behind it. On core 0 some 26 us of low clock lie between 115 and 150 us alone: a mean of 0.63 of levels 1.0 and 0.5 is (1 - 0.63) x 2 x 35 us. R4, the right family, had 208.5: it counted the v groups only and not the scores, the transposes and idle products at half clock, nor the losses of the middle and of pair 0's order. It was given 0.11 beside the remark "No row shows how such a block counts"; an unpriced risk that could cost 15 us deserved more. Its condition, thin products "for themselves", holds only in part: between scores of 512 columns they do no harm (e2), and with the idle time left in, 99 columns save the clock of no core in pair 0 (e1). With the idle time filled, 33 columns lose it and 99 keep it (e6 against e5), and 33 keep it too with products of 512 columns between (e9 against e5). So idle time and narrow passes with nothing wide between them act together; how much each counts was not separated, as what filled the idle time was wide work.

In the old order both were absent: the DMAs of q_wide bought scores of 512 columns, which stood between the passes of v.

## What to carry

A wide product can be worth more than it computes: before replacing it by narrow ones that are faster at the full clock, ask which work around it keeps the clock up, and price the stretch at half clock. When work is moved earlier, list what runs on the engine that holds it, at the new time and not at the old. And try the parts of a change alone: here GpSimd's long operations out of VectorE's way (clears moved, three waits) were worth 8 us with the old attention, and the whole change hid it.

## What the runs showed of the hardware

- TensorE's clock fell to 1.2 GHz in a stretch in which the engine was busy all of the time (e5, core 1: PE busy 1.00 of each us, clock 1.00, 0.90, 0.50). It fell on all eight cores of e5 in such a stretch with passes of 33 columns and on none of e6 with passes of 99. A group of 32 f32 passes of 128x33 that ran at 7.01 us did not bring it back on any core of the changed kernel, e3 or e7; groups of 99, 99, 66 and 33 columns did on six of sixteen cores in pair 1 (e1, e4: 5.36 to 5.42 us) and on none in pair 0, where it came back in k1(1,0), among products of 256 columns.
- A VectorE operation on one row of 512 elements takes 0.44 us or 6.04, by what GpSimd does: clears, too, which read nothing, hold it. The Trainium skill, "SBUF — State Buffer", section "Who interferes with whom", has copies, casts and tensor_scalar in their two-port modes contend with GpSimd, and operations with two SBUF inputs with a GpSimd operation that reads SBUF, whoever starts second being blocked until the first is done. The traces agree (tensor_scalar 0.55 to 2.49 us, tensor_tensor 0.69 to 2.85), and waits of one line each undo it.
- Four row groups on 32 rows each, into four banks, start 0.12 us apart as a round of four at 2.4 GHz and 0.215 at 1.2.
